# Value projection of a gated cross-attention block: tokens as the stationary operand, 128 weight columns moving

### What is the reference?

```
def _L0_xattn_ref(query, key, value, position_ids, src_mask, Wq, Wk, Wv, Wo):
    q = (query @ Wq).reshape(nb, q_len, H, D).transpose(0, 2, 1, 3)
    k = (key @ Wk).reshape(nb, q_len, KVH, D).transpose(0, 2, 1, 3)
    v = (value @ Wv).reshape(nb, q_len, KVH, D).transpose(0, 2, 1, 3)
    ...
    q = q * cos + _rotate_half(q) * sin
    k = k * cos + _rotate_half(k) * sin
    scores = jnp.einsum('bhqd,bhkd->bhqk', q, k) / jnp.sqrt(jnp.float32(D))
    ...
    x = jnp.einsum('bhqk,bhkd->bhqd', attn, v)
    x = x.transpose(0, 2, 1, 3).reshape(nb, q_len, H * D)
    return x @ Wo
...
x = x + jnp.tanh(g_xattn[0]) * _L0_xattn_ref(_layernorm(x, axis=-1), ctx_4096, ctx_4096, ...)
x = x + jnp.tanh(g_ffn[0]) * _L0_ffn_ref(_layernorm(x, axis=-1), ...)
```

### Which lines change?

The value projection becomes a function of its own, `project_values`. It takes 128 tokens of the context as the stationary operand and the 128 weight columns of the head as the moving one, four token tiles one after the other into the four column ranges of the bank. The result has tokens on the partitions; ScalarE copies it straight to v_tok. The four transposes of each value projection (`turn_values`), VectorE's copy (`keep_values`) and the semaphore `v_turned` go; `swap_done` no longer counts the values.

```
+                def project_values(j):
+
+                    u = SEQ.index(f"V{j}")
+                    bank_free(u)
+                    for t in range(GT):
+                        tok = slice(j * GROUP + t * P, j * GROUP + (t + 1) * P)
+                        done = three_products(proj_ps[u % 2][:, t * D:(t + 1) * D], [
+                            (c_hi[:, c, tok], c_lo[:, c, tok], wkv_hi[:, 1, c, :], wkv_lo[:, 1, c, :])
+                            for c in range(EC)])
+                    done.then_inc(proj_done, 1)
...
-                def turn_values(j):
-
-                    u = SEQ.index(f"V{j}")
-                    pe.wait_ge(swap_done, it * PROJ + (u + 1))
-                    pe.wait_ge(y_added, it * YT if start or j == 1 else it * YT - GT)
-                    for t in range(GT):
-                        last = nc.tensor.transpose(y_ps[j][:, t * D:(t + 1) * D],
-                                                   swapped[:, u % 2, t * P:(t + 1) * P], eye[:, :])
-                    last.then_inc(v_turned, 1)
...
                 def copy_values(name):
                     u, _, _ = projection(name)
+                    j = int(name[1])
                     act.wait_ge(proj_done, it * PROJ + (u + 1))
-                    staging_free(u)
-                    nc.scalar.copy(swapped[:, u % 2, :], proj_ps[u % 2][:, :]).then_inc(swap_done, 1)
+                    act.wait_ge(attn_done, tick0)
+                    nc.scalar.copy(v_tok[:, j * GT:(j + 1) * GT, :].rearrange("p t d -> p (t d)"),
+                                   proj_ps[u % 2][:, :]).then_inc(v_copied, 1)
...
-                def keep_values(j):
-                    dve.wait_ge(v_turned, it * GROUPS + (j + 1))
-
-                    dve.wait_ge(attn_done, tick0)
-                    nc.vector.tensor_copy(v_tok[:, j * GT:(j + 1) * GT, :].rearrange("p t d -> p (t d)"),
-                                          y_ps[j][:, :]).then_inc(v_copied, 1)
...
-                project_context("V0")
+                project_values(0)
...
-                        project_context("V1")
+                        project_values(1)
```

More of the change, by code:

```diff
@@ L210, in flamingo_block @@
         rope_done = sem("rope_done")
-        v_turned = sem("v_turned")
         v_copied = sem("v_copied")
@@ L442, in times_sin @@
                     u, r, grp = projection(name)
-                    pool.wait_ge(swap_done, it * PROJ + (u + 1))
+                    pool.wait_ge(swap_done, it * ROT + (r + 1))
                     nc.gpsimd.tensor_tensor(swapped[:, u % 2, :], swapped[:, u % 2, :],
@@ L572, in staging_free @@
                         _, r, _ = projection(SEQ[u - 2])
-                        if r is None:
-                            act.wait_ge(v_turned, it * GROUPS + (int(SEQ[u - 2][1]) + 1))
-                        else:
+                        if r is not None:
                             act.wait_ge(rope_done, it * ROT + (r + 1))
@@ L798, in times_cos @@
                     u, r, grp = projection(name)
-                    dve.wait_ge(swap_done, it * PROJ + (u + 1))
+                    dve.wait_ge(swap_done, it * ROT + (r + 1))
                     dve.wait_ge(rope_done, it * ROT + max(r - 1, 0))
@@ L892, in iteration @@
                     split_tile(3)
-                keep_values(0)
                 if start:
@@ L981, in iteration @@
                                                 ALU.subtract).then_inc(o_lo_ready, 1)
-                    if s == 0:
-                        keep_values(1)
                 return add_output
@@ L1186, in bank_free @@
                     if r is None:
-                        pe.wait_ge(swap_done, it * PROJ + (u - 1))
+                        pe.wait_ge(v_copied, it * GROUPS + (int(SEQ[u - 2][1]) + 1))
                     else:
                         pe.wait_ge(cos_done, it * ROT + (r + 1))
+                def project_values(j):
[7 more added lines that the diff above has]
+                    done.then_inc(proj_done, 1)
                 def project_context(name, ahead=0):
@@ L1200, in project_context @@
                         bank_free(u)
-                    k = "KV".index(name[0])
                     cols = slice(grp * GROUP, (grp + 1) * GROUP)
@@ L1208, in project_context @@
                         done = three_products(proj_ps[u % 2][:, :], [
-                            (wkv_hi[:, k, c, :], wkv_lo[:, k, c, :], c_hi[:, c, cols], c_lo[:, c, cols])],
+                            (wkv_hi[:, 0, c, :], wkv_lo[:, 0, c, :], c_hi[:, c, cols], c_lo[:, c, cols])],
                             begin=c == 0, end=c == EC - 1)
@@ L1251, in project_output @@
                             pe.wait_ge(y_added, it * YT)
-                            pe.wait_ge(v_copied, it * GROUPS + (t + 1))
                         else:
@@ L1284, in iteration @@
                     pe.wait_ge(trig_ready, TRIG_COPIES)
-                if first:
-                    turn_values(0)
                 project_query(0, 0)
-                if not first:
-                    turn_values(0)
                 if first and not start:
-                    pe.wait_ge(v_copied, it * GROUPS + 1)
                     project_output(-1, [0])
@@ L1356, in iteration @@
                         last.then_inc(done, 1)
-                    if s == 0:
-                        turn_values(1)
                     if s == TICKS - 1 and turnover:
```

### What does the profiler show before the change?

The page is one execution under the profiler, slowest core; times in us unless marked ns, Lnnn a source line. Parts: engine busy times, 40 slices in busy tenths (PEclk is TensorE's granted clock), DMA queues, the critical chain, the costliest instruction groups (busy, mean ns, idle before and its releaser), DMA issues.

```text
span 1332.8 us, 22507 instructions
## 1 busy us (share of the span) xinstructions
PE 1264.2 (95%) x7984; PEld 1032.3 (77%) x7984; DVE 938.6 (70%) x1430; ACT 480.1 (36%) x765; POOL 464.7 (35%) x271
## 2 busy tenths in 40 slices
PE   4799999999999999997999999999999999989998
PEld 4687878788787878785787878787878878768886
DVE  5676767676767777686776767676767676897664
ACT  4333333434334333343433343343433333432110
POOL 4324332433434342445424333433342333540000
PEclk9899999999999999998999999999999999999999
DMA  9111010010101001112100010101010010100101
GB/s 334 63 32 48 32 34 30 31 47 31 47 31 47 31 31 31 48 48 95 48 33 34 31 47 31 47 31 47 16 47 31 31 47 8 64 0 9 40 32 48
DMA packets 18044, 60.71 MB, mean 46 GB/s; under 512 B 2512, under 2 KB 2640, under 8 KB 17616
## 3 DMA queue, kind: packets, MB, share of 16 engines
q1 hardware_dynamic: 16768, 57.43, 12.6%
q0 software_dynamic: 768, 2.10, 0.5%
q10 hardware_dynamic: 464, 0.60, 0.1%
HBM read 55.92 MB, written 4.19 MB: 45 GB/s over the span
## 4 chain that ended last, share of the span: by engine, by line
issue 37%; PE 36%; POOL 17%; DVE 6%; ACT 2%; POOLq 0%; DVEq 0%; ACTq 0%
POOL swapped L445 10%; PE proj_ps L1171 7%; PE proj_ps L1173 6%; PE proj_ps L1172 6%; PE y_ps L1171 3%; PE y_ps L1173 3%; PE y_ps L1172 3%; POOL wq_lo L399 3%; DVE q_rot L818 3%; PE score_ps L1317 2%; PE attn_ps L1354 2%; POOL wkv_lo L399 2%; POOL wo_lo L399 2%; ACT swapped L585 1%; DVE expo L762 1%
## 5 line engine op out<-in xcount | busy, mean ns | idle before, releaser
L445 POOL TENSOR_TENSOR swapped<-swapped,sin_t 128x512 f32<-128x512 f32 x160 | 224.9, 1405 | 526.4 <-ACT swapped L585 526.3
L1171 PE MATMUL y_ps<-wo_hi,o_hi 128*128 128x512 f32 x512 | 206.8, 404 | 15.8 <-DVE o_lo L980 10.9
L1171 PE MATMUL proj_ps<-x_hi,wq_hi 128*128 128x512 f32 x512 | 207.9, 406 | 4.6 <-DVE x_lo L768 4.6
L836 DVE SCALAR_TENSOR_TENSOR resid<-y_ps,gate_gain,resid 128x512 f32<-128x512 f32 x256 | 186.7, 744 | 35.7 <-PE y_ps L1173 34.9
L818 DVE TENSOR_TENSOR q_rot<-straight,swapped 128x512 f32<-128x512 f32 x128 | 169.3, 1322 | 53.9 <-DVE straight L803 31.7
L1173 PE MATMUL proj_ps<-x_hi,wq_lo 128*128 128x512 f32 x512 | 201.2, 393 | 0.0
L1172 PE MATMUL proj_ps<-x_lo,wq_hi 128*128 128x512 f32 x512 | 201.0, 392 | 0.0
L1173 PE MATMUL y_ps<-wo_hi,o_lo 128*128 128x512 f32 x512 | 200.4, 391 | 0.0
L1172 PE MATMUL y_ps<-wo_lo,o_hi 128*128 128x512 f32 x512 | 199.9, 390 | 0.0
L584 ACT COPY swapped<-proj_ps 64x512 f32<-64x512 f32 x160 | 93.4, 584 | 196.6 <-PE proj_ps L1173 167.4
L980 DVE TENSOR_TENSOR o_lo<-attn_ps,o_hi 128x512 fp32r<-128x512 f32 x128 | 82.5, 685 | 112.2 <-ACT o_hi L670 111.8
(11 more groups left out here) (156 smaller groups left out, 2007.4 us busy)
## 6 DMA issues: line engine op xcount, KB each, us to landing
wq_raw<-wq_dram SPq DMA_DIRECT2D x32, 512.0 KB, 3.3
wo_raw<-wo_dram SPq DMA_DIRECT2D x32, 512.0 KB, 3.3
wkv_raw<-wkv_dram SPq DMA_DIRECT2D x15, 512.0 KB, 3.2
out_dram<-q_rot SPq DMA_DIRECT2D x16, 256.0 KB, 2.0
wo_raw<-ctx_t_dram SPq DMA_DIRECT2D x4, 512.0 KB, 5.4
resid<-x_dram SPq DMA_DIRECT2D x4, 512.0 KB, 12.2
resid<-x_dram SPq DMA_DIRECT2D x1, 2048.0 KB, 18.2
wq_raw<-ctx_t_dram SPq DMA_DIRECT2D x3, 512.0 KB, 3.7
```

Source lines behind the costliest of these rows:

```text
L445: nc.gpsimd.tensor_tensor(swapped[:, u % 2, :], swapped[:, u % 2, :], sin_t[:, grp * GROUP:(grp + 1) * GROUP], ALU.mult).then_inc(sin_done, 1)
L836: nc.vector.scalar_tensor_tensor(out=r, in0=y_ps[t % 2][:, :], scalar=gate_gain[:, 0:1], in1=r, op0=ALU.mult, op1=ALU.add).then_inc(y_adde ...
L1171: nc.tensor.matmul(ps, l_hi, r_hi, start=begin and i == 0, stop=False)
```

### How long did it take before?

| what | before |
|---|---|
| time, median of 3 runs (lowest to highest) | 1334.73 us (1333.23 to 1336.04) |
| the profiled execution: its own time | 1334.67 us |
| its span in the profile | 1332.8 us |
| mean granted TensorE clock | 0.987 |
| TensorE matmul busy | 1264.2 us, 95% |
| TensorE weight load busy (overlaps the matmuls) | 1032.3 us, 77% |
| VectorE busy | 938.6 us, 70% |
| ScalarE busy | 480.1 us, 36% |
| GpSimd busy | 464.7 us, 35% |

### What was predicted before the run?

TensorE was taken as the bound: 4.92 us of short products replace 3.34 us of old products and transposes, 1.58 us more per projection, 51 us over 32; with some more added, 1388 us, range 1350 to 1470 us.

### Did it help?

Slower: a run takes 6.0% more time than it did.

| what | before | after |
|---|---|---|
| time, median | 1335.38 us (4 runs) | 1414.62 us (4 runs, 1413.90 to 1416.89) |
| ratio, 95% interval | | 1.0602 (1.0585 to 1.0618) |
| span of the profiled execution | 1332.8 us | 1412.1 us |
| granted TensorE clock | 0.987 | 0.990 |
| from the scores of one iteration's tick 0 to those of the next (inner loop) | 71.23 us | 76.90 us |

The account below looks back on a forecast made before the run.

Parts of the forecast that it names:

- TensorE bounds the kernel: Whole kernel: TensorE is busy 95% of the span, so value projection gains or losses arrive almost whole in the end time.
- the step on the transposes: Each value projection: the four transposes hold TensorE from 495.70 to 496.28, so dropping them saves 0.58 us.
- A short product has a weight load that no longer hides: Value projection: 48 matmuls of 128 columns at 0.1025 us each, 4.92 us, priced from the attention product.
- The sixteen: Attention product, 494.06 to 495.70: sixteen TensorE entries of 0.1025 us each, used to price the short value products.
- The two rivals in the rate of the products: Value products: either 0.205 us each, 1543 us in all (one in eight), or about 54 ns, 1311 us (no separate chance).
- the first rival: Value products: each costs a whole fp32 attention product, 0.205 us; projection 9.84 us, kernel 1543 us; chance one in eight.
- the shorter loads of the transposes: Value products: loads stream in 140 ns, about 54 ns a matmul, 2.6 us for 48, kernel 1311 us; no separate chance.

### Why the prediction had the direction right and the size too small

**The main cause.** The change makes TensorE load a new 128-column stationary operand for every 128 moving columns, 48 loads for each value projection in place of 12. The load sets the pace: products start every 0.112 us, where 128 moving columns alone would need about 0.057 us, a fourth of the 0.23 us at which the old 512-column products start (an estimate from that row). A projection takes 5.48 us in place of 2.95. With the old product put back, and all else of the change left in, the kernel took 1336.8 us against 1414.6: the short products are worth 77.8 of the 79.2 us.

That it is the load, and not the rate of short moving operands, three kernels show. With 64 columns moving the spacing stayed at 0.112 us (at full clock). With 64 stationary columns it fell to 0.060 us and the kernel took 1340.4 us. With 256 columns moving it was 0.120 us, and twice the work cost 15 us. A fixed cost of a product, or a slower rate of short moving operands, does not fit all three. What is not separated is the load from the number of partitions of the result, which halves with the stationary columns. The Trainium skill has a rule for the load: "TensorE: Matmul & The Clock Gate", under "LDWEIGHTS (loading the stationary operand)", gives a load time of the number of stationary columns over 1.2, in ns, which is 107 ns for 128 columns and 53 for 64. With 128 stationary columns the step of 112 ns agrees, and is 5 ns longer. The kernel with 64 does not test the rule, as its step of 60 ns is also about what its 128 moving columns need (57). The load records themselves are longer than the rule gives, 192 ns at the median with 128 columns and 135 with 64; with 128 they start about 112 ns apart, so neighbours overlap.

**What the prediction said, step by step.**

- TensorE bounds the kernel, so that its gains and losses arrive almost whole. Right for the loss: an iteration of the inner loop grew by 76.90 - 71.60 = 5.30 us against the kernel with the old product, for two projections that grew by about 2.5 to 2.6 us each. Wrong for the gain, see the step on the transposes.
- A short product has a weight load that no longer hides, and costs what one record of the attention product costs, 0.1025 us, 4.92 us a projection. (The sixteen that the prediction calls instructions are records, two of each fp32 product.) The mechanism was right and the size was low: 0.1117 us a step. The difference is 48 times 0.009 = 0.44 us a projection, or 14 us in all. The attention product has the same number of stationary columns, over half the rows, and another type; which of these makes the 9 ns was not tried. The load records differ by less, 188 ns and 192.
- Dropping the four transposes saves 0.58 us a projection, 18.6 us in all. This step failed. With the old product and no transposes the kernel was 0.25% slower than before, not 1.4% faster. The saving was given back in two places.
- The two rivals in the rate of the products did not come: neither 0.205 us, as the fp32 attention product has over two records, nor 54 ns, as the shorter loads of the transposes suggested. For the first rival the range had been stretched upward.

Summed again with the measured terms: 48 times 0.1117 = 5.36 us, less the 2.76 us of the twelve old products, is 2.60 us; times 32 it is 83 us, and with nothing saved on the transposes the time would be about 1418 us. 1414.6 was measured, 1388 predicted.

**Where the saving on the transposes went.** V0 and V1 are the value projections of an iteration's two token groups. Behind V0, TensorE reaches the output projection that closes the last iteration and needs VectorE to have emptied a bank. That chain begins when the first query projection ends, and its length does not depend on the transposes: 474.26 to 480.71, 6.45 us, before, and 501.94 to 508.38, 6.44 us, after. Its longest piece is VectorE's sum for the first query head, 2.82 us in both kernels beside GpSimd's split of wq, where such a sum takes 0.69 us alone. The transposes of V0 had stood in TensorE's slack; without them its wait there is 0.85 us in place of 0.37. TensorE before and in the changed kernel:

```profile
480.71 0.50 PE L1171 MATMUL y_ps<-wo_hi,o_hi 128*128 128x512 f32 x1 [0.37 <-DVE resid L836]
```

```profile
508.38 0.50 PE L1160 MATMUL y_ps<-wo_hi,o_hi 128*128 128x512 f32 x1 [0.85 <-DVE resid L828]
```

Behind V1 more was lost than saved: with the old product and no transposes, the stretch from the scores of tick 0 to those of tick 1 fell from 12.20 to 11.60 us, and the next one, to tick 2, rose from 14.32 to 15.26. ScalarE's copy of the first query head of tick 1 began 6.99 us after the attention product before and 6.98 in that kernel. It stands behind the exponential and so behind VectorE's score shift, which ended 0.55 us behind the end of GpSimd's split of wo in either kernel. The copy of the second head came earlier, 8.49 us after the attention product in place of 9.15. So GpSimd multiplies both heads without a pause. VectorE's sum for the first head, which reads two operands in SBUF, then falls into GpSimd's second product and takes 1.71 us in place of 0.69. The residual update behind it is late, and TensorE waits 0.70 us. The changed kernel shows it too, GpSimd's two products in one row, then VectorE and TensorE:

```profile
532.50 2.81 POOL L444 TENSOR_TENSOR swapped<-swapped,sin_t 128x512 f32<-128x512 f32 x2 [2.49 <-ACT swapped L582]
534.15 1.71 DVE L817 TENSOR_TENSOR q_rot<-straight,swapped 128x512 f32<-128x512 f32 x1 [0.64 <-DVE straight L802]
535.78 0.74 DVE L828 SCALAR_TENSOR_TENSOR resid<-y_ps,gate_gain,resid 128x512 f32<-128x512 f32 x1
536.58 0.50 PE L1160 MATMUL y_ps<-wo_hi,o_hi 128*128 128x512 f32 x1 [0.70 <-DVE resid L828]
```

A kernel with the old product, no transposes, and GpSimd's second product held until that sum was done took 1322.3 us, where the same kernel without the hold took 1336.8: the overlap is the cause, and without it the removal of the transposes is worth 12.7 us against the kernel before, measured beside it at 1335.0 us. My first idea, that VectorE came early because it had lost its own copy, was tried and fell: with the copy given back to VectorE the kernel took 1338.6 us and TensorE's wait for the residual update stayed at 23.2 us in all. VectorE reached its score shift later there, and the shift still ended 0.54 us behind the end of GpSimd's split.

The Trainium skill has the rule for this overlap: "SBUF — State Buffer", under "SBUF: two separate sides", says that a VectorE operation with two inputs in SBUF and a GpSimd operation that reads SBUF exclude each other for the whole instruction. The trace agrees: the sum that began at 534.15 ended at 535.86, 0.55 us behind the end of GpSimd's record at 535.31. VectorE's score shift, with two inputs in SBUF as well, ended 0.54 us behind the end of GpSimd's split of wo in the same iteration.

This also explains VectorE's busy time. It lost 32 copies of 0.69 us, 22 us, and its q_rot sums grew from a mean of 1322 to 1439 ns (15 us over 128) and its score shifts from 806 to 960 ns (10 us over 64). The median sum is 0.69 us in both kernels, so some sums were held up before the change too.

Whether the added hold on GpSimd helps the changed kernel itself, or the kernel before, was not tried.

### What carries over to other kernels?

Where the stationary operand changes with every product, count the loads, not the columns: here a load of 128 fp32r columns (0.112 us) costs as much time as about 256 moving columns, so an operand order with clearly fewer than that moving behind each load pays for it, and 0.112 us times the number of loads is the price to set against whatever the order saves. When work is taken off the critical engine, look at what comes earlier for it: in this kernel 0.6 us less before a tick made two other engines collide for 1.0 us, and only with one added wait, worth 14.5 us, did the removal show in the time. When an engine's instruction count falls and its busy time stays, as VectorE's did here, look for instructions that have become longer.

### What did the runs show of the hardware?

- The spacing of fp32r products with 128 stationary columns is 0.112 us with 64 and with 128 moving columns, 0.120 us with 256, and 0.23 us with 512 (three start in 0.69 us). With 64 stationary and 128 moving columns it is 0.060 us.
- With 64 moving columns behind each load, the granted clock fell from 0.99 to 0.50 within the value projections (over the span it was 0.914), and the kernel took 1503.3 us, 89 us more than with twice the columns. At the lower clock the spacing was 0.213 us in place of 0.112, so it goes with TensorE's clock. With 128 moving columns and the same number of loads the clock stayed at 1.00. Moving less made it slower. It was one run; what it was in the 64-column products that let the clock fall was not separated.
- In every place read here, VectorE operations with two inputs in SBUF ended 0.54 to 0.56 us behind the end of the GpSimd operation they ran beside: the score shift behind the split of wo, whether it took 1.20 us or 1.79 in tick 1, and the q_rot sum behind the split of wq (2.82 us) or the product of the second head (1.71 us, 0.69 alone). The shift that started earlier against that end became longer and ended no sooner. The longer score shift did not keep the saving of V1 from arriving once the q_rot sum was freed (1322.3 us); what the kernel would take with the shift freed as well was not tried.
